# A graph and expert kernel: TensorE's groups written as a loop, and relations' rows gathered with a constant lead

### What does this kernel compute?

```python
h = layernorm(x)
m = clifford_linear(h[src] * rel[edge_type], msg_w, msg_b)
m = m * sigmoid(rel[edge_type] @ gate_w.T + gate_b)
m = m * max(deg_src[src] * deg_dst[dst], 1) ** -0.5
x = x + clifford_linear(h + segment_sum(m, dst), upd_w, upd_b)
f = layernorm(x)
w = softmax(mean(f) @ Wr + br)          # mean over a batch axis of size 1
y = relu(bn1(einsum('bfd,edh->bfeh', f, W1) + b1))
y = relu(bn2(einsum('bfeh,ehk->bfek', y, W2) + b2))
x = x + einsum('bfed,fe->bfd', einsum('bfeh,ehd->bfed', y, Wo) + bo, w)
```

### Which lines change?

TensorE's program for groups 0 to 20 becomes one loop body that runs 21 times; the counts that it waits for are computed from the loop's index, and groups 21 to 25 follow as straight code. For equal bodies, `END` becomes 8 (g + 1) + 2 (10, 18, 26, 34, ... 178, 186, 189, 193, 196), and the superblocks' ring slots are constants in the body. The next group's transposes move from step s6 to s7 and its router from s7 to s8; the softmax is split over s8 and s9; the transposes of the expert weights move from s0 to s1 and the bias product from s1 to s3; hT and wg have one buffer instead of two. GpSimd's order changes as well: after superblock J of the node rows, the relations' rows are gathered up to J + 7, instead of spread so that both end together.

```diff
-    ends = []
+    needed = []
     for t0, w in groups:
         p = min(1.0, (t0 + w) * P / n)
-        reach = e * p + 5.5 * sqrt(e * p * (1 - p))
-        ends.append(min(nsb, ceil(reach / SE)))
+        needed.append(min(nsb, ceil((e * p + 5.5 * sqrt(e * p * (1 - p))) / SE)))
+    pairs = sum(w == 2 for t0, w in groups)
+    step = max(NH, round(2 * P * e / (n * SE) / NH) * NH)
+    lead = max([needed[g] - step * (g + 1) for g in range(pairs)] + [1])
+    ends = [min(nsb, step * (g + 1) + lead) for g in range(pairs)]
+    for g in range(pairs, len(groups)):
+        ends.append(max(needed[g], ends[-1] if ends else 1))
     ends[-1] = nsb
+    loop = max(0, min(pairs - 2, sum(x < nsb for x in ends) - 2))
...
                     for J in range(early_h, NSB):
                         pool.wait_ge(mm, J - NH + 1)
                         gather(htab, H, gh, src, J, J % NH)
-                        upto = NSB - (NSB - NR) * (NSB - 1 - J) // (NSB - NH) if NSB > NR else NSB
+                        upto = min(NSB, J + NR - NH + 1)
                         while r < upto:
                             pool.wait_ge(prod, r - NR + 1)
                             gather(rtab, R, gr, typ, r, r % NR)
...
                         for s in range(NE + 2):
-                            if s == 0:
+                            if s < NE:
+                                layer(w1, hT, s, done1)
+                            if 0 < s <= NE:
+                                pe.wait_ge(z_free, done1[s - 1] + ZS)
+                                layer(w2, h1[:, (s - 1) % 2, :, :], s - 1, done2)
+                            if s == 1:
                                 pe.wait_ge(wg_ready, g + 1)
                                 o, no_w = y_slot()
                                 for t in range(nt):
-                                    last = pe.transpose(o[0:NE, t * P:(t + 1) * P], wg[:, g % 2, t, :], ident[:, :])
+                                    last = pe.transpose(o[0:NE, t * P:(t + 1) * P], wg[:, t, :], ident[:, :])
                                 last.then_inc(y_full, 1)
...
-                def sb_pe(J):
-                    col = pe.value_load(base_i[0:1, J:J + 1], min_val=0, max_val=512 - W)
+                def sb_pe(J, j):
+
+                    col = pe.value_load(base_i[0:1, ds(J, 1)], min_val=0, max_val=512 - W)
...
+                def group(steps, g, nt, nxt, last_nxt, early, late, g0):
+
+
+                    hx_pe, x2_pe, ht_pe, router_pe, ffn = steps
+
+                    def hook(p):
+                        if p == "s1" and nxt:
+                            hx_pe(g + 1, nxt)
+                        if p in EARLY:
+                            for j in early[EARLY.index(p)]:
+                                sb_pe((g - g0) * STEP + j, j)
+                        if p == "s4" and nxt:
+                            if not last_nxt:
+                                rezero(g + 1)
+                            x2_pe(g + 1, nxt)
+                        if p == "s7" and nxt:
+                            ht_pe(g + 1, nxt)
+                        if p == "s8" and nxt:
+                            router_pe(g + 1, nxt)
+                        if p in LATE:
+                            for j in late[LATE.index(p)]:
+                                sb_pe((g - g0) * STEP + j, j)
+
+                    ffn(g, nt, hook)
...
+                    if LOOP:
+                        with pe.Fori(0, LOOP) as g:
+                            steps = program(Ring(ZS, z.n, g * Z_GROUP), Ring(YS, y.n, g * Y_GROUP))
+                            group(steps, g, 2, 2, False, shares(1, 1), shares(2, 0), 0)
+                    steps = program(Ring(ZS, z.n + LOOP * Z_GROUP), Ring(YS, y.n + LOOP * Y_GROUP))
+                    for g in range(LOOP, NG):
+                        group(steps, g, tiles[g], tiles[g + 1], g + 2 >= NG, shares(g + 1, 1) if g + 1 < NG else none,
+                              shares(g + 2, 0) if g + 2 < NG else none, g)
```

More of the change, by code:

```diff
@@ L33, in sizes @@
         t += w
-    ends = []
+    needed = []
     for t0, w in groups:
         p = min(1.0, (t0 + w) * P / n)
-        reach = e * p + 5.5 * sqrt(e * p * (1 - p))
-        ends.append(min(nsb, ceil(reach / SE)))
+        needed.append(min(nsb, ceil((e * p + 5.5 * sqrt(e * p * (1 - p))) / SE)))
[5 more added lines that the diff above has]
+        ends.append(max(needed[g], ends[-1] if ends else 1))
     ends[-1] = nsb
-    assert n < nt * P and ends[0] > 0
-    return nt, nsb, groups, ends
+    assert n < nt * P
+    loop = max(0, min(pairs - 2, sum(x < nsb for x in ends) - 2))
+    return nt, nsb, groups, ends, step, loop
 def build(nc, a, out, n, e, nrel):
@@ L46, in build @@
     ALU, ACT, AX = mybir.AluOpType, mybir.ActivationFunctionType, mybir.AxisListType
-    NT, NSB, GROUPS, END = sizes(n, e)
+    NT, NSB, GROUPS, END, STEP, LOOP = sizes(n, e)
     NG = len(GROUPS)
@@ L90, in build @@
         hxT = sb("hxT", [P, 2, T])
-        hT = sb("hT", [P, 2, 2, T])
+        hT = sb("hT", [P, 2, T])
+        kmx = sb("kmx", [P, 2, D + 2])
         h1 = sb("h1", [P, 2, 2, T])
@@ L120, in build @@
         mx = sb("mx", [P, 2])
-        wg = sb("wg", [P, 2, 2, NE])
+        wg = sb("wg", [P, 2, NE])
+        lg = sb("lg", [P, 2, NE])
         hflat = H[:, :, :].rearrange("p a b -> p (a b)")
@@ L147, in build @@
         ones0 = h2flat[0:1, 3 * D:3 * D + P]
-        km = hT[:, :, :, :].rearrange("p a b c -> p (a b c)")[:, 0:2 * 258].rearrange("p (k c) -> p k c", k=2)
+        km = kmx
         zrow = hxT[0:1, :, :].rearrange("p a b -> p (a b)")[:, 0:DX]
@@ L199, in build, with __init__ @@
         class Ring:
-            def __init__(self, size):
-                self.size, self.n = size, 0
+            def __init__(self, size, first=0, base=0):
+                self.size, self.n, self.base = size, first, base
             def next(self):
                 self.n += 1
-                return (self.n - 1) % self.size, self.n
+                return (self.n - 1) % self.size, self.base + self.n
+        Z_GROUP, Y_GROUP = 2 * NE + 2, NE + 6
         def z_at(i):
@@ L220, in build @@
         LATE = ("s5", "s6", "s8", "s9")
+        assert STEP % NH == 0 and Z_GROUP % ZS == 0 and Y_GROUP % YS == 0
         def branches(eng, fast, general):
@@ L402, in _ @@
                 act.wait_ge(tab_r, 32)
+                act.sem_inc(z_free, ZS)
                 def copy(o, i_):
@@ L426, in x2_act @@
                         t0, nt = GROUPS[g]
-                        act.wait_ge(y_free, deg_fill[g])
+                        act.wait_ge(y_free, deg_fill[g] + YS)
                         s_.activation(dd[:, 0:nt], dd[:, 0:nt], ACT.Sqrt).then_inc(dd_sd, 1)
@@ L433, in ht_act @@
                         z_ = full()
-                        copy(hT[:, g % 2, :, 0:wide[g]], z_[:, :, 0:wide[g]]).then_inc(z_free, 1)
+                        copy(hT[:, :, 0:wide[g]], z_[:, :, 0:wide[g]]).then_inc(z_free, 1)
                     def soft_act(g):
@@ L438, in soft_act @@
                         act.wait_ge(sm_in, g + 1)
-                        s_.activation(wg[:, g % 2, 0:nt, :], wg[:, g % 2, 0:nt, :], ACT.Exp).then_inc(sm_exp, 1)
+                        s_.activation(lg[:, 0:nt, :], lg[:, 0:nt, :], ACT.Exp).then_inc(sm_exp, 1)
                     def layer(l, e_, o, wide_):
@@ L477, in hook @@
                                 x2_act(g + 1)
-                            if p == "s6":
+                            if p == "s7":
                                 ht_act(g + 1)
-                            if p == "s7":
+                            if p == "s8":
                                 soft_act(g + 1)
@@ L503, in fills @@
                         no += NE + 2 + 2 + GROUPS[k + 1][1]
-                    return no + 2 + 3 + 1
+                    return no + 1 + 4 + 1
                 def general_fills(g):
@@ L539, in z_slot @@
                         i, no = z.next()
-                        if no > ZS:
-                            pe.wait_ge(z_free, no - ZS)
+                        pe.wait_ge(z_free, no)
                         return z_at(i), no
@@ L545, in y_slot @@
                         i, no = y.next()
-                        if no > YS:
-                            pe.wait_ge(y_free, no - YS)
+                        pe.wait_ge(y_free, no)
                         return Yp[:, i, :], no
@@ L556, in turn, with hx_pe, x2_pe @@
                         return no
-                    turned, normed = {}, {}
-                    def hx_pe(g):
+                    turned, normed = [0], [0]
+                    def hx_pe(g, nt):
                         pe.wait_ge(hx_ready, g + 1)
-                        turned[g] = turn(hgA, GROUPS[g][1])
-                    def x2_pe(g):
-                        nt = GROUPS[g][1]
+                        turned[0] = turn(hgA, nt)
+                    def x2_pe(g, nt):
                         pe.wait_ge(at_ready, g + 1)
@@ L570, in x2_pe @@
```

(114 more changed lines are left out.)

### What did one profiled run look like?

One profiled execution on the slowest core, in us unless ns is written; L12 is line 12 of the kernel. 1 busy time (PEld: TensorE's weight loads), 2 busy tenths in 40 slices (PEclk: granted clock), 3 DMA queues, 4 the chain that ended last, 5 costly groups with the idle time before them and its releaser, 6 DMA issues.

```text
span 2195.8 us, 30543 instructions
## 1 busy us (share of the span) xinstructions
PE 1873.9 (85%) x11605; PEld 1642.8 (75%) x11605; DVE 789.1 (36%) x1685; ACT 607.4 (28%) x1267; POOL 1596.8 (73%) x1587
## 2 busy tenths in 40 slices
PE   4936786898998987998988988998988988989998
PEld 4726675787886876887877877877877777878898
DVE  5952232433332333333333333333333333333342
ACT  4620121322221321222221322221322222222345
POOL 3857777777777777777777777777777777777740
PEclk9975798989999999999998999989998998999999
DMA  7285334434434434434434434434434434434430
GB/s 209 82 263 148 104 108 108 110 105 112 112 104 111 112 103 111 111 105 111 112 103 112 110 105 112 111 104 112 110 105 112 110 104 113 110 104 110 111 74 5
DMA packets 111151, 245.93 MB, mean 112 GB/s; under 512 B 27340, under 2 KB 60452, under 8 KB 111012
## 3 DMA queue, kind: packets, MB, share of 16 engines
q0 software_dynamic: 75264, 208.83, 35.3%
q1 hardware_dynamic: 34476, 34.03, 4.9%
q10 hardware_dynamic: 1272, 1.16, 0.2%
HBM read 230.47 MB, written 13.44 MB: 111 GB/s over the span
## 4 chain that ended last, share of the span: by engine, by line
POOL 58%; issue 19%; PE 14%; DMA 4%; DVE 3%; ACT 0%; DVEq 0%; ACTq 0%; POOLq 0%
POOL H L308 32%; POOL R L308 27%; PE z L603 4%; PE agg L645 4%; DMA H<-h_table,src 3%; PE y L633 2%; PE y L518 2%; DVE H L760 2%; DVE H L939 1%; DMA small<-in_gb 1%; PE y L578 0%; PE y L576 0%; ACT h L445 0%; PE agg L535 0%; PE y L625 0%
## 5 line engine op out<-in xcount | busy, mean ns | idle before, releaser
L308 POOL DMA_INDIRECT R<-r_table,typ x784 | 812.3, 1036 | 267.4 <-issue 238.6
L308 POOL DMA_INDIRECT H<-h_table,src x784 | 776.1, 990 | 253.3 <-issue 244.8
L445 ACT ACTIVATE h<-z,bns 128x256 f32<-128x256 f32 (+1 forms) x832 | 411.0, 547 | 891.0 <-PE z L603 887.4
L645 PE MATMUL agg<-S,H 128*86 128x64 f32 x4704 | 470.9, 266 | 195.8 <-DVE H L939 195.7
L645 PEld LDWEIGHTS agg<-S,H 128*86 128x86 f32 x4704 | 456.3, 181 | 232.3 <-issue 225.6
L939 DVE TENSOR_TENSOR H<-H,R 128x1040 f32<-128x1040 f32 x196 | 242.9, 1239 | 762.9 <-DMA H<-h_table,src 762.9
L603 PE MATMUL z<-hT,big 128*128 128x256 f32 (+1 forms) x1664 | 428.6, 406 | 0.0
L603 PE MATMUL z<-h,big 128*128 128x256 f32 (+1 forms) x1664 | 375.8, 369 | 0.0
L633 PE MATMUL y<-big,h 128*128 128x256 f32 x1568 | 373.6, 380 | 0.1
L603 PEld LDWEIGHTS z<-hT,big 128*128 128x128 f32 x1664 | 328.6, 214 | 44.1 <-issue 0.3
L603 PEld LDWEIGHTS z<-h,big 128*128 128x128 f32 x1664 | 302.3, 191 | 38.0 <-ACT h L445 0.6
(11 more groups left out here) (124 smaller groups left out, 769.9 us busy)
## 6 DMA issues: line engine op xcount, KB each, us to landing
R<-r_table,typ POOLq DMA_INDIRECT x784, 2.8
H<-h_table,src POOLq DMA_INDIRECT x784, 2.8
h_table<-big SPq DMA_DIRECT2D x7, 910.0 KB, 10.9
big<-in_x SPq DMA_DIRECT2D x7, 896.0 KB, 13.3
acc<-in_x SPq DMA_DIRECT2D x23, 256.0 KB, 3.0
out<-acc SPq DMA_DIRECT2D x23, 256.0 KB
big<-in_w SPq DMA_DIRECT2D x16, 256.0 KB, 8.4
big<-in_wo SPq DMA_DIRECT2D x8, 256.0 KB, 9.0
```

Source lines behind the costliest of these rows:

```text
L308: pool.indirect_dma_start(out=ring[:, slot, b * DX:(b + 1) * DX], out_offset=None, in_=tab, in_offset=bass.IndirectOffsetOnAxis(ap=ix[:, J ...
L445: last = s_.activation(o[:, m, 0:wide_], z_[:, m, 0:wide_], ACT.Relu, bias=bns[:, l, 1, c:c + 1], scale=bns[:, l, 0, c:c + 1])
L645: last = pe.matmul(AGG[0:M3, m, ds(col, W)], H[:, J % NH, b * DX + m * M3:b * DX + (m + 1) * M3], S[:, J % 2, b, :], start=False, stop=Tru ...
```

### What were the times without the change?

| | |
|---|---|
| time, median of 3 runs | 2199.06 us (2196.0 to 2201.91) |
| the profiled execution | 2197.68 us, span 2195.8 us |
| TensorE (PE) busy | 1873.9 us (85%) |
| GpSimd (POOL) busy | 1596.8 us (73%) |
| VectorE (DVE), ScalarE (ACT) busy | 789.1 us (36%), 607.4 us (28%) |
| chain that ended last | POOL 58%, issue 19%, PE 14%, DMA 4%, DVE 3% |
| instruction DMA queues | 1.54 MB and 0.37 MB, 0.3% and 0.1% of the DMA engines |

### What happened to the run time?

Slower: a run takes 1.3% more time than it did.

| | before | after |
|---|---|---|
| time, median | 2198.72 us (2196.0 to 2203.14) | 2227.35 us (2226.92 to 2227.86) |
| ratio, 95% interval | | 1.0127 [1.0114, 1.014] |
| span of the profiled execution | 2195.8 us | 2226.6 us |

The kernel is 1.27% slower, 28.6 us by the medians and 30.8 us by the two profiled spans. From the page after: the span, the queue that fetches instructions (packets, MB, share of the DMA engines), the shares of the chain that ended last, and the gathers (busy us, mean ns of one, idle us before them).

What follows compares the result with a forecast made beforehand. The prediction took GpSimd's gather pace to bound most of the span, then late H rows and TensorE's work behind them to set the end: 2199 + 41.7 - 1.8 - 6 = 2233 us, between 2222 and 2256.

Steps and rivals of the forecast that it cites:

- The shift of 41.7 us by gather counting: GpSimd's gathers behind the node rows needed for group 22's sums: 8 superblocks of 4 fewer, at 1.303 us, so 41.7 us later.
- stays near 2120 us: End of GpSimd's last gather: unchanged near 2120 us, as there are 1568 gathers before and after.
- The tail behind the decisive landing: TensorE's work from the decisive H rows to the end: the same, less 1.8 us and 6 us.
- -1.8 us for one superblock less: TensorE's work behind the decisive H rows: one superblock less lies in it, -1.8 us.
- The 6 us for the softmax of the two narrow groups: Two narrow groups at the end: expert weights' transposes no longer wait for the softmax, some 3 us each, -6 us.
- The loop costs nothing that the runs show: TensorE's loop over groups: register arithmetic and jump fit in about 9 us of slack per 84 us group.
- The two rivals: Strongest ways to another outcome: 2173 us through faster gathers, or 2300 us through TensorE's register waits.
- The way to a time that is not slower: GpSimd's gathers: a loop gives 3% back, about 60 us: 2173 us; chances 0.06 faster, 0.05 within 0.3%.
- The way to 2300 us: TensorE's register waits cost 13 us a group, holding GpSimd up 4 us in 21 groups: 2300 us; no separate chance.

### Why was the prediction right?

The forecast was 2233 us, between 2222 and 2256; 2227.35 us was measured. Direction and mechanism held. Two terms of its sum were off by 10 to 15 us each, in opposite directions; that the total came within 6 us is in part luck.

**The main cause is the order in which GpSimd gathers.** The kernel's end hangs on the node rows that VectorE needs ahead of the sums of group 22; behind them lie some 180 us of TensorE work (181.8 us before, 184.8 us after, from the landing of these rows to the end). With relations' rows gathered seven superblocks ahead to the end, these node rows come later although the number of gathers is the same. With only the line that sets this order changed in the kernel before, it took 2228.91 us against 2198.26 us. With only that line put back in the new kernel, it took 2194.95 us. So the order is worth 30.7 us in the old program and 32.4 us in the new one, more than the whole measured loss of 28.6 us. Built up part by part from 2198.26 us, the new order gives 2228.91 (+30.7), the new END 2239.5 (+10.6), the moved steps of TensorE's program 2224.89 (-14.6) and the loop 2227.35 us (+2.5, within the intervals).

**The shift of 41.7 us by gather counting: right in itself.** The forecast counted 32 gathers fewer behind the decisive node rows, at 1.303 us each. In the traces the gathers from the decisive landing to GpSimd's end take 105.8 us before (20 superblocks) and 63.4 us after (12), a difference of 42.4 us. The part of it that comes from END (186 superblocks needed instead of 185) was 10.6 us, give or take some 5, in the run that added only this to the new order, where 8 gathers of 1.303 us are 10.4 us.

**The step that failed first: GpSimd's last gather "stays near 2120 us", as the number of gathers is the same.** It ended at 2105.2 us, so the decisive landing moved by 27.8 us and not by 41.7 us. The forecast took the 1.303 us of a gather as GpSimd's own pace. It is not: 0.95 us of work and 0.30 us between gathers make 1.25 us, and the rest is time in which a gather is held up by VectorE. A gather that starts while VectorE works on an operation with two inputs in SBUF ends 0.8 to 0.9 us after that operation. With VectorE's product and its addition of a bias cut to one column each, the old kernel took 2125.55 us beside 2196.8 us and its last gather ended at 2041.5 us, near the 2043 us at which it was expected if every gather took 0.95 us. The moved steps changed how these operations fall against the gathers: the gathers were busy 1588.4 us before (812.3 + 776.1) and 1574.5 us after. With the cut in both kernels, their last gathers ended 4.3 us apart instead of 14.6 us. Of the gain, the traces put 4.0 us to collisions with the product, 5.8 us to the bias and 4.3 us to the operation that builds the one-hot matrix S; the last was not tried by a run.

The Trainium skill's page SBUF — State Buffer, in Who interferes with whom, states that a VectorE instruction with two SBUF inputs contends with a GpSimd instruction that reads SBUF. Its section Summary: rules for kernel authors adds that the second of the two to issue is blocked until the first has ended. The trace agrees: two gathers of the kernel before that began inside the product and inside the bias addition ended 0.91 and 0.83 us after it.

**The tail behind the decisive landing: +3.0 us measured against -7.8 us forecast** (-1.8 us for one superblock less, -6 us for waits on the softmax). The 6 us for the softmax of the two narrow groups were not there to be won. The forecast read them from ScalarE's rows in the chain of waits. TensorE's timeline of the kernel before (start, us) shows at the first of the two places that it worked right through, and it did so at the second:

```profile
2131.59 1.03 PE L633 MATMUL y<-big,h 128*128 128x256 f32 x4
2132.46 0.51 PE L591 MATMUL y<-wr,hT 128*128 128x8 f32 x4
2132.82 1.14 PE L603 MATMUL z<-h,big 128*128 128x128 f32 x8
2133.80 2.21 PE L633 MATMUL y<-big,h 128*128 128x256 f32 x8
```

Behind the decisive landing TensorE stood idle 1.8 us in all there. Two things took the forecast's gain away: TensorE's clock behind a stretch without work, and short stops further on. TensorE now runs dry before the decisive rows come: it stands idle 4.26 us ahead of the zeroing of AGG, against 0.97 us. That idle time itself adds nothing, as the landing is 5.5 us ahead of the zeroing in the new kernel and 5.6 us in the old one. But TensorE's granted clock behind it is partly at the lower level (1.2 GHz) in the new kernel, where it was at the upper one (2.4 GHz); the forecast had no term for this. The first rows are windows of the new kernel, the last one is of the kernel before (length, TensorE's busy time with its instructions, granted clock, DMA share, GB/s):

```profile
2040.00:2050.00 10.00, 5.74 (x24) 0.84 0.36 102
2050.00:2056.00 6.00, 6.00 (x21) 0.70 0.40 110
```

```profile
2020.00:2030.00 10.00, 10.00 (x50) 1.00 0.41 109
```

The twenty matrix products ahead of group 22's normalisation, from the first of them to the next expert layer, took 6.5 us (from 2049.52 to 2056.02) instead of 4.4 us (from 2020.80 to 2025.23). Counted from the start of the zeroing (2047.37 and 2019.61) it is 8.65 us instead of 5.62 us, 3.0 us more. From there to the end both kernels take 170.6 us: one superblock less gives 1.8 us back, and about as much goes to short stops at the new places of the steps.

**The loop costs nothing that the runs show: right.** The forecast left it out of the sum because TensorE had about 9 us of slack in a group of 84 us. With the loop written out again the new kernel took 2224.89 us, ratio 1.0125 [1.0108, 1.0142] against 1.0127 [1.0114, 1.014] with it.

**The two rivals: fell.** The way to a time that is not slower had less instruction traffic give GpSimd 3% of its time. The loop cut the instruction queue from 1.54 to 0.34 MB, but the last gather ended at 2105.2 us with the loop and at 2101.5 us without it. GpSimd did get 14.6 us faster, for another reason. The way to 2300 us had the loop's register waits use up TensorE's slack and hold GpSimd up. GpSimd's waits for an H slot after TensorE's work are 15.5 us in all in the new kernel, none over 0.3 us, and TensorE is busy 352.98 us in 400 us against 354.09 us before. The sum of that rival doesn't come out either: 4 us in each of 21 groups are 84 us, which on top of 2233 us makes 2317 us.

### What carries over to other kernels?

When one engine feeds another in order, count at the last point where the consumer becomes the limit how many of the feeder's issues still lie behind what that point needs; the total number of issues doesn't tell. Don't run one of two streams ahead to the very end if the consumer needs them in pairs: let its lead shrink, which was worth 31 to 32 us here. And before the mean time of an instruction is used as a constant, look at its shortest and its longest: here the difference was another engine's doing, and it moved when that engine's work moved.

### What did the runs show of the hardware?

An indirect gather issued by GpSimd took 0.95 us alone and 0.30 us passed between two. One that started within VectorE's product (1.24 us) took up to 2.1 us (2.08 us in the kernel before, 2.03 us in the new one). Cutting the two largest such operations of VectorE to one column shortened the kernel by 71 us (2196.8 to 2125.55 us), though VectorE was busy only 36% of the time and on the chain for 3%. A feeder's collisions with an engine that looks idle can thus be worth 3% of the time.
